# Cross-attention and a quantized feed-forward layer on one core: four transfers issued by another engine, and a loop that turns at another block

**Profiler page.** How to read it: one execution, slowest core, us unless ns; L and a number is a source line. 1 busy time by engine, 2 the same in 40 slices (tenths; PEclk the granted TensorE clock), 3 DMA queues, 4 the chain that set the end, 5 groups by cost and what they waited for, 6 DMA issues and landing times.

```text
span 1991.6 us, 34066 instructions
## 1 busy us (share of the span) xinstructions
PE 1876.8 (94%) x9081; PEld 1541.2 (77%) x9081; DVE 1617.9 (81%) x2359; ACT 1425.1 (72%) x2952; POOL 1206.3 (61%) x1019
## 2 busy tenths in 40 slices
PE   7779998989898989989999999999999999999998
PEld 7667787778787868877788878878878788788876
DVE  5478887878787878866889888988888888888887
ACT  5277676667575757656787778777877787778775
POOL 2034443434343434446797779777977788788776
PEclk9889999999999999989999999999999999999999
DMA  7423343333333334238301100110011011101100
GB/s 272 146 55 97 113 118 107 112 112 112 111 114 107 116 109 112 87 129 321 114 14 43 43 23 21 43 43 19 24 43 43 1 43 43 43 0 42 43 22 22
DMA packets 140351, 158.48 MB, mean 80 GB/s; under 512 B 72929, under 2 KB 85473, under 8 KB 138161
## 3 DMA queue, kind: packets, MB, share of 16 engines
q1 hardware_dynamic: 140208, 157.07, 25.0%
HBM read 96.61 MB, written 60.42 MB: 79 GB/s over the span
## 4 chain that ended last, share of the span: by engine, by line
PE 72%; DVE 11%; issue 6%; ACT 6%; POOL 1%; ACTq 0%; DVEq 0%; POOLq 0%
PE score L1672 11%; PE score L1675 10%; PE work L1049 8%; PE work L1687 8%; PE work L1004 6%; PE work L1085 6%; PE tbank L1702 5%; PE tbank L1705 5%; PE work L1705 3%; PE tbank L1071 3%; PE work L1702 3%; DVE y L1576 2%; ACT prob L756 2%; DVE total L901 2%; DVE pT L866 2%
## 5 line engine op out<-in xcount | busy, mean ns | idle before, releaser
L1576 DVE SCALAR_TENSOR_TENSOR y<-score,s_col,y 128x512 f32<-128x512 f32 x768 | 575.6, 750 | 136.3 <-ACT y L1490 95.7
L1443 POOL TENSOR_TENSOR z_sum<-z_sum,z_part 128x512 f32<-128x512 f32 x320 | 411.3, 1300 | 46.3 <-ACT z_part L1507 44.5
L1431 POOL TENSOR_TENSOR a<-y,a 128x512 fp32r<-128x512 f32 x256 | 331.6, 1295 | 170.6 <-ACT y L1499 152.9
L1672 PE MATMUL score<-hT,w 128*128 128x512 f32 x1024 | 404.6, 395 | 2.5 <-issue 0.5
L1675 PE MATMUL score<-hT,w 128*128 128x512 f32 x1024 | 399.5, 390 | 0.0
L645 POOL TENSOR_TENSOR prob<-prob,inv 128x1232 f32<-128x1232 f32 x64 | 144.1, 2251 | 392.4 <-DVE inv L903 392.4
L1507 ACT ACTIVATE z_part<-tbank,s_col 128x512 f32<-128x512 f32 x320 | 209.8, 687 | 117.1 <-PE tbank L1705 108.5
L756 ACT ACTIVATE prob<-prob,neg_peak 128x77 f32<-128x77 f32 x1024 | 275.0, 356 | 2.2 <-DVE neg_peak L895 2.2
L1672 PEld LDWEIGHTS score<-hT,w 128*128 128x128 f32 x1024 | 192.1, 188 | 64.8 <-DVE y L1576 14.7
L1687 PE MATMUL work<-a,w 128*128 128x512 f32 x768 | 218.9, 393 | 5.0 <-POOL a L1431 4.9
L1675 PEld LDWEIGHTS score<-hT,w 128*128 128x128 f32 x1024 | 192.3, 188 | 37.4
(11 more groups left out here) (113 smaller groups left out, 3386.9 us busy)
## 6 DMA issues: line engine op xcount, KB each, us to landing
x_sb<-in_x SPq DMA_DIRECT2D x16, 1024.0 KB, 6.3
res<-in_x SPq DMA_DIRECT2D x64, 256.0 KB, 3.4
w_kept_dram<-made SPq DMA_DIRECT2D x16, 1024.0 KB, 5.1
x_kept_dram<-res SPq DMA_DIRECT2D x64, 256.0 KB, 2.0
x<-x_kept_dram SPq DMA_DIRECT2D x16, 1024.0 KB, 5.2
out_x<-x SPq DMA_DIRECT2D x64, 256.0 KB, 2.4
w<-w_kept_dram SPq DMA_DIRECT2D x16, 576.0 KB, 11.7
codes<-in_fc_q SPq DMA_DIRECT2D x32, 256.0 KB, 5.4
```

The costliest lines, as they stand in the source:

```text
L1431: nc.gpsimd.tensor_tensor(a[:, f % 2, LO, :], y[:, f % 2, :], a[:, f % 2, HI, :].bitcast(F32), ALU.subtract).then_inc(a_lo, 1)
L1443: nc.gpsimd.tensor_tensor(z_sum[:, c + 1, :], z_sum[:, c + 1, :], z_part[part_of(f, c)][:, :], ALU.add).then_inc(z_added, 1)
L1576: nc.vector.scalar_tensor_tensor(out=y[:, f % 2, :], in0=g_bank[:, k, :], scalar=s1_col[:, k, f:f + 1], in1=y[:, f % 2, :], op0=ALU.mult, ...
L1672: nc.tensor.matmul(g_bank[:, k, :], w[f][:, hi], hT[par][:, HI, k, :], start=True, stop=False)
```

**Timings so far.**

| what | us |
|---|---|
| median of 3 runs (1988.42 to 1989.2) | 1989.01 |
| the profiled execution's own time | 1993.69 |
| its span in the profile | 1991.6 |
| TensorE busy in the span | 1876.8 (94%) |
| VectorE busy | 1617.9 (81%) |
| ScalarE busy | 1425.1 (72%) |
| GpSimd busy | 1206.3 (61%) |

**Task.**

```python
q, k, v = heads(ln(x) @ w_q.T + b_q), heads(ctx @ w_k.T + b_k), heads(ctx @ w_v.T + b_v)
attn = softmax(where(mask == 0, -1e9, q @ k.T / sqrt(32)))
x = x + merge(attn @ v) @ w_out.T + b_out
h  = ln(x) * ln_gamma + ln_beta
w1, w2 = (fc_q - 128) * fc_scales        # groups of 128 rows
y  = silu(h @ w1 + fc1_bias)
x  = x + 0.5 * (y @ w2 + fc2_bias)
```

**Change tried.**

`load_codes` and `keep_made` move from SyncE's program to ScalarE's. They stand in the second quarter of a sequence's body (g = 1), ahead of `a_his`, and the last `keep_made` at ScalarE's end. In the feed-forward layer ScalarE's body is cut in two at block 7, and its loop runs from block 7 of one sequence to block 6 of the second next; the order of the instructions is unchanged there. The other engines' loops turn where they did.

```diff
 on_sync (attention), body(b, par):
             store_x2(b - 2, 3)
-            keep_made(b - 1)
-            load_codes(b)
             load_v(b + 1, 1 - par)
 on_sync, end():
-            keep_made(LAST)
 on_scalar (attention):
+        def load_codes(f):
+            if exists(f):
+                nc.scalar.dma_start(codes[:, 0:DM], ...q2...).then_inc(codes_in, 16)
+                nc.scalar.dma_start(codes[:, DM:2 * DM]..., ...q1...).then_inc(codes_in, 16)
+                nc.scalar.dma_start(s2_row[:, :], ...s2...).then_inc(codes_in, 16)
+        def keep_made(f):
+            if exists(f):
+                act.wait_ge(code_lo, f + 1)
+                act.wait_ge(s_lo, f + 1)
+                act.wait_ge(lo_summed, f + 1)
+                nc.scalar.dma_start(...w_dram...f..., made[:, :].bitcast(F32)).then_inc(made_kept, 16)
 body(b, par):
                 if g == 0:
                     a_his(b - 1, 1 - par, 3)
                     sum_lo(b - 1, 1 - par)
+                elif g == 1:
+                    keep_made(b - 1)
+                    load_codes(b)
+                    a_his(b, par, g - 1)
                 else:
                     a_his(b, par, g - 1)
 end():
             sum_lo(LAST, 1)
+            keep_made(LAST)
 feed_forward, on_scalar:
+    TURN = 7
             act.wait_ge(halved, 2)
-            begin(0, 0)
-        def body(b, par):
-            for f in range(NF):
-                if f:
-                    begin(b, f)
+        def blocks(b, par, fs):
+            for f in fs:
+                begin(b, f)
                 ...
-            if exists(b + 1):
-                begin(b + 1, 0)
-        run(act, start, body, end)
+        early, late = range(TURN), range(TURN, NF)
+        start()
+        blocks(0, 0, early)
+        blocks(0, 0, late)
+        blocks(1, 1, early)
+        with act.Fori(1, BATCH // 2) as pair:
+            blocks(pair * 2 - 1, 1, late)
+            blocks(pair * 2, 0, early)
+            blocks(pair * 2, 0, late)
+            blocks(pair * 2 + 1, 1, early)
+        blocks(LAST, 1, late)
+        end()
```

More of the change, by code:

```diff
@@ L532, in load_x @@
                 head.load_x(sp, b)
[L534 to L551, removed]
         def load_mask(b, par):
@@ L759, in exps @@
                     ins.then_inc(exp_done, 1)
+        def load_codes(f):
+            if exists(f):
+                nc.scalar.dma_start(codes[:, 0:DM], one(q2.rearrange("(f p) n -> f p n", p=P), f)
+                             .rearrange("o p n -> (o p) n")).then_inc(codes_in, 16)
+                nc.scalar.dma_start(codes[:, DM:2 * DM].rearrange("p (k n) -> p k n", n=P),
+                             one(q1.rearrange("(k p) (f n) -> f p k n", p=P, n=P), f)
+                             .rearrange("o p k n -> (o p) k n")).then_inc(codes_in, 16)
+                nc.scalar.dma_start(s2_row[:, :], one(s2, f)[:, 0:DW].rearrange("o n -> (o n)").partition_broadcast(P)
+                             ).then_inc(codes_in, 16)
+        def keep_made(f):
[3 more added lines that the diff above has]
+                act.wait_ge(lo_summed, f + 1)
+                nc.scalar.dma_start(one(w_dram, f).rearrange("o p n -> (o p) n").bitcast(F32),
+                             made[:, :].bitcast(F32)).then_inc(made_kept, 16)
         def hi_codes(f):
```

**Estimate beforehand.** In the feed-forward part TensorE was taken to set the time. The sum 1989 - 3.5 + 9.6 + 1 gave about 1996 us, put at 1994.5 us for jumps partly hidden by other engines' lag, between 1984 and 2003.

**Effect.** The edit saved 1.5% of the run time.

The changed kernel takes 1958.32 us (median of four runs, 1955.66 to 1961.51), the kernel before 1988.72 us: a ratio of 0.9848, 95% interval 0.9831 to 0.9865. It is about 30 us faster; the forecast was 1994.5 us. The profiled execution of the kernel before took 1993.69 us, 5 us above its median, so the two profiles differ by somewhat more (37.7 us of span) than the medians.

The account below looks back on a forecast made before the run.

Parts of the forecast that it names:

- the attention term: Attention: ScalarE takes over four transfer issues a sequence, mostly hidden in 3.28 us of idle time; put at 1 us loss.
- SyncE gains time that nobody waits for: Attention: SyncE, relieved of the transfer issues, gains time, but no engine waits for it; no gain counted.
- The feed-forward term: Feed-forward part: moving ScalarE's loop jump removes 3.5 us and adds 9.6 us, about 6 us slower.
- The old jump: Feed-forward, behind a sequence's first activation: five jumps cost TensorE about 0.7 us each; removing them saves 3.5 us.
- The new jump ahead of block 7: Feed-forward: ScalarE has no slack there, so six jumps stall TensorE 1.6 us each, 9.6 us.
- One reading: Feed-forward, block 7: ScalarE's first activation starts only about 1.4 us before TensorE wants its bank back.
- The strongest way to the other side: Feed-forward: new jump stalls nobody, its fetch overlapping earlier work; only 3.5 us left, 1984 us; faster by over 0.2%: 0.23.

**Why the prediction was wrong.**

**The main cause.** ScalarE's attention loop jumps back five times, and in the kernel before it stood still 7.5 to 8.3 us at each jump (5.15 and 3.13 us in one of them), 40.6 us in all, waiting for its own instructions. The change put new instructions ahead of that loop, so that its first instruction moved from place 318 to place 330 of ScalarE's program, and the gaps vanished. That this is the cause is shown: the kernel before with twelve idle instructions ahead of the loop, and no transfer moved, took 1952.44 us against 1989.49 us (ratio 0.9816), had none of these gaps, and moved no packet of instructions from 298 to 780 us, where the kernel before moved 24. With one idle instruction it took 1989.39 us and kept all the gaps, the second of them one instruction nearer the head of the loop. TensorE hung on the gaps: it waited for what ScalarE had not copied, and behind one such wait of 4.79 us it ran at half its clock for 2.6 us.

**The step that failed** was the attention term, put at 1 us of loss, where attention gained 34 us. It took the issues' own time, held it against the idle time at their place, and left everything else in attention as it was. The cost was judged well: the trace after shows all four issues hidden in the same 3.28 us of idle time. But the forecast priced the jumps of the feed-forward loop alone, left out what attention's five cost, and took added instructions as nothing but their duration. Moving instructions into an engine's program also moves all code behind them, and that was worth 34 us: the attention part of the change alone measured 1955.57 us against 1989.49 us (ratio 0.9826).

**SyncE gains time that nobody waits for: nothing speaks against it.** The idle instructions alone brought as much as the attention part of the change did (1952.44 and 1955.57 us); a gain from the relieved queue can't be told from zero. The Trainium skill, "Trainium Kernel Development and Optimization", section "Key Constraints", says that transfers issued from several engines run on the same 16 DMA engines and save only issue time. These two runs agree with it.

**The feed-forward term: right in direction and mechanism, a little large.** The old jump, behind the first activation of a sequence, was to give back 3.5 us. With the turn moved, and attention left as it was, TensorE's waits for GpSimd there fell from 4.9 us to 1.7 us. The new jump ahead of block 7 was to cost 1.6 us six times, 9.6 us. In the trace after, ScalarE stands still 1.28 us there instead of 2.0 us, VectorE waits 1.44 us for it, and TensorE's eight matmuls take 2.93 us instead of 1.83 us: 1.1 us, six times 6.6 us. The wait reaches TensorE as forecast, by VectorE's three additions. (One reading was off and is not in the sum: what lies 1.4 us ahead of TensorE's next use of the bank is the end of ScalarE's activation, and not its start.) Net the forecast was 6 us slower; 6.6 less 3.2 is 3.4 us, and with the feed-forward part alone the kernel measured 1992.88 us, 1.0018 of the time before, 1.6 to 5.4 us slower.

**The strongest way to the other side** that was named, a new jump that stalls nobody, did not happen. The gain came from a place that the forecast left out, though the trace before showed it: ScalarE's waits there hold 40.6 us of "issue" ahead of its copies to `pT`, ten times, with VectorE and TensorE waiting behind them.

What stays open: why a gap takes 2.9 to 5.3 us in attention but 2.0 us in the feed-forward loop. In attention SyncE's loads keep the DMA engines near 400 GB/s in most of a first gap of 5.15 us, in the feed-forward part they are almost idle (4 GB/s); that the fetch waits behind those loads is argued, not tried. The load alone doesn't sort the gaps: at three of the five jumps the first gap is the long one, at two the second (4.66 and 4.89 us, with 257 and 152 GB/s moved in them, against 37 to 86 GB/s in the three short ones), but the two short first gaps, of 2.87 and 3.34 us, had 254 and 286 GB/s. Why the feed-forward loop kept its gaps when it had been reckoned to begin at a border is open too, and no start between one and twelve instructions further on was tried.

**What to carry to other kernels.**

An "issue" gap ahead of the first instructions behind a loop's jump, there at every turn, was here a wait for code; count it times the turns before anything else, and see whether another engine hangs on it. The view may also put such a gap down to another engine: the feed-forward loop's stood as waits for TensorE. The gap depended on where the loop began in that engine's program, so a change that adds instructions ahead of a loop can gain it (and, though no run here tried it, lose it), and a change's effect should be tried against idle instructions of the same number. A loop can be moved by a few waits that are met at once: twelve instructions of them, run once, left a gain of 37 us.

**What the runs showed of the hardware.**

Unexpected was the size: one more instruction ahead of the loop changed nothing in the time (0.9999), twelve more made the whole kernel 1.8% faster (0.9816). A loop of 278 instructions (counted in the trace, one turn) that began at place 318 fetched code at every jump, from place 330 not at all; in the changed kernel one of 304 from place 330 ran without a gap too. Loops of 411 and 414 instructions in the feed-forward part kept a gap of 1.2 to 2.3 us at each jump, wherever these runs had them begin.
